# Gathering 4 of every 44 steps of an edge scan on TensorE with 0/1 matrices

### Which function is being tuned?

```python
N, C, E = 6250, 256, 200000          # nodes, channels, edges (dst is sorted)
res = layernorm(x)
h = batch_norm(res @ w1.T + b1, g1, bt1)
diff = h[src] - h[dst]
m = segment_max(diff, dst, N)        # 0 for a node without edges
hg = gelu(batch_norm(concat([h, m]) @ wg.T + bg, gg, btg))
x = x + batch_norm(hg @ w2.T + b2, g2, bt2) + res
# then x + the weighted sum over 8 experts of a three-layer network of layernorm(x)
```

### What does the change do?

The scan is regrouped: a round has 44 steps in eleven groups of four, with 35 rounds and 24 steps left over (1564 steps). In rounds 1 to 34, POOL gathers the first ten groups; the eleventh is gathered by TensorE. The row-major table is loaded back from HBM and kept in SBUF in a high and a low part (`zh`, `zl`, 49 blocks of 128 nodes). For each block a 0/1 matrix of 128 nodes by 4 x 128 edges says which edge reads which node: DVE builds 25 of the 49 by a comparison, ACT the other 24 in two passes (`Abs`, `Relu`). TensorE multiplies each by both parts, in 8 matmuls, and adds up over the blocks; ACT copies the result into the ring. The 0/1 matrices pass through seven slots. The source indices of the gathered steps are transposed once, stored to HBM, and broadcast to all partitions in each round.

`zT` no longer stays in SBUF: it goes to HBM, is split in parts beside the scan in pieces of 784 columns, as the expert weights are in pieces of 768, and is read back for the graph layer's product, which now runs behind the 34 rounds instead of inside the last 28. The scan step waits for its predecessor by a semaphore (`s_ch`) in place of a drain. The digit one-hots are made 46 columns a round in five parts instead of 27 in three. Semaphores used only at the beginning are cleared and used again.

```diff
-GRP = 6
-NG = 3
+GRP = 4
+NG = 11
 STEPS = GRP * NG
-ROUNDS = 87
-WIN = ROUNDS * STEPS
+ROUNDS = 35
+REST = 24
+WIN = ROUNDS * STEPS + REST
+PSLOT = STEPS - GRP
+PG = ROUNDS - 1
+SLOTS = 7
+NDVE = (NT + 1) // 2
+NACT = NT // 2
-HCOL = 27
+HCOL = 46
+HB = ((0, 10), (10, 19), (19, 28), (28, 37), (37, 46))
...
             def _(pool):
...
+                def gather(i, g):
+                    pool.wait_ge(s_st[g], 16 * i)
+                    pool.wait_ge(s_ch, STEPS * i - STEPS + GRP * (g + 1) + 1)
+                    wait(pool, s_stage, (NG - 1) * i - (NG - 1) + g + 1)
+                    for j in range(GRP):
+                        pool.indirect_dma_start(ring[:, g * GRP + j, :], None, ztab,
+                                                bass.IndirectOffsetOnAxis(ap=stage[:, g, j:j + 1], axis=0)).then_inc(s_g[g], 16)
+
                 with pool.Fori(1, ROUNDS) as i:
+                    for g in range(NG - 1):
+                        gather(i, g)
+                for g in range(REST // GRP):
+                    gather(ROUNDS, g)
...
             def _(act):
+                def result(i, par):
+                    act.wait_ge(s_st[NG - 1], 16 * i)
+                    act.wait_ge(s_ch, STEPS * i + GRP)
+                    wait(act, s_ohf, NT * i)
+                    act.activation(ring[:, PSLOT:STEPS, :].rearrange("p s n -> p (s n)"), banks(2 + 2 * par, 2),
+                                   ACT.Copy).then_inc(s_pe, 1)
+                def distance(i, par, nth, n):
...
+                        wait(act, s_ohf, NT * i + b - SLOTS + 1)
+                    act.activation(oh[:, b % SLOTS, :], ids[:, par, :], ACT.Abs, bias=nodeneg[:, b:b + 1]).then_inc(s_ab, 1)
+                def one_hot(i, n):
+                    b = 2 * n + 1
+                    wait(act, s_ab, NACT * i + n + 1)
+                    act.activation(oh[:, b % SLOTS, :], oh[:, b % SLOTS, :].bitcast(F32), ACT.Relu, bias=ones[:, 0:1],
+                                   scale=-1.0).then_inc(s_oha, 1)
+                def body(i, par, nth, piece):
+                    for g in range(NG - 1):
+                        index(i + 1, g)
+                        if g == 0 and not (isinstance(i, int) and i == 0):
+                            result(i, 1 - par)
+                        for n in range(NACT * g // (NG - 1), NACT * (g + 1) // (NG - 1)):
+                            distance(i, par, nth, n)
+                            if n:
+                                one_hot(i, n - 1)
+                        if g == 4 and piece is not None:
+                            high(piece)
+                    one_hot(i, NACT - 1)
...
             def _(dve):
-                def scan_group(i, g):
-                    for k in range(g * GRP, (g + 1) * GRP):
-                        wait(dve, s_g[k], 16 * i + 16)
...
-                        dve.drain()
+                def chain(i, k):
...
+                    if k % GRP == 0:
+                        if g == NG - 1 and not (fixed and i == 0):
+                            wait(dve, s_pe, i)
+                        else:
+                            wait(dve, s_g[g], 16 * GRP * i + 16 * GRP)
+                    if not (fixed and STEPS * i + k == 0):
+                        wait(dve, s_ch, STEPS * i + k)
...
+                    dve.scalar_tensor_tensor(out=ring[:, k, :], in0=ring[:, before, :],
+                                             scalar=pen[:, bass.ds(STEPS * i + k, 1)], in1=ring[:, k, :],
+                                             op0=ALU.add, op1=ALU.max).then_inc(s_ch, 1)
+                def one_hot(i, par, nth, n):
+                    b = 2 * n
...
+                        wait(dve, s_ohf, NT * i + b - SLOTS + 1)
+                    dve.tensor_tensor(oh[:, b % SLOTS, :], ids[:, par, :], nodef[:, b:b + 1].to_broadcast([P, 4 * P]),
+                                      ALU.is_equal).then_inc(s_ohd, 1)
+                def body(i, par, nth, piece):
+                    for k in range(STEPS):
+                        chain(i, k)
+                        for n in range(NDVE * k // STEPS, NDVE * (k + 1) // STEPS):
+                            one_hot(i, par, nth, n)
+                        if k % 9 == 4 and k // 9 < len(HB):
+                            digit_hots(i, k // 9)
...
+                        if k == 24 and piece is not None:
+                            low(piece)
...
             def _(pe):
+                def body(i, par, nth, piece):
...
+                        wait(pe, s_pe, i - 1)
+                    for b in range(NT):
+                        if b % 2 == 0:
+                            wait(pe, s_ohd, NDVE * i + b // 2 + 1)
+                        else:
+                            wait(pe, s_oha, NACT * i + b // 2 + 1)
...
+                        for s in range(4):
+                            o = ps[:, 2 + 2 * par + s // 2, s % 2 * C:(s % 2 + 1) * C]
+                            hot = oh[:, b % SLOTS, s * P:(s + 1) * P]
+                            pe.matmul(o, hot, zh[:, b, :], start=b == 0 and s % 2 == 0, stop=False, skip_group_check=True)
+                            r = pe.matmul(o, hot, zl[:, b, :], start=False, stop=b == NT - 1, skip_group_check=True)
+                        r.then_inc(s_ohf, 1)
+                        if b % 10 == 4:
+                            counts(i, b // 10)
```

More of the change, by code:

```diff
@@ L61 @@
 EW = 3 * KC * C
+PW = EW // 2
 STEPN = NE * (NT // TPC)
-assert NCH * TPC == NT and WIN * P >= E and HROUNDS * HCOL == WIN and HROUNDS < ROUNDS
+assert NCH * TPC == NT and WIN * P >= E and (P - 1) * WIN < E and PG * HCOL == WIN and PG % 2 == 0 and PG == 4 * NE + 2
 class Plan:
@@ L336, in store @@
                 def store(c, last):
+                    wait(sp, s_zc, 2 * c + 2)
+                    sp.dma_start(zT_d[:, :, bass.ds(c * CW, CW)], zc[:]).then_inc(s_zts, 16)
                     wait(sp, s_xr, c + 1)
@@ L419, in z_out @@
                     wait(act, s_zst, c + 1)
+                    wait(act, s_zts, 16 * c + 16)
                     for m in range(KC):
@@ L576, in _ @@
                 table(NCH - 1)
[L584 to L599, removed]
+        oh = plan.at("oh", [P, SLOTS, 4 * P], F32R, places["oh"])
+        ids = plan.at("ids", [P, 2, 4 * P], F32, places["ids"])
+        srcf = plan.at("srcf", [P, PG * 4], F32, places["part_hi"] + P * 4)
+        part = plan.at("part", [P, PIECE], F32, places["part"])
+        part_hi = plan.at("part_hi", [P, PIECE], F32R, places["part_hi"])
+        srcTs = plan.at("srcTs", [P, 2, P], F32, places["part"])
+        zh = plan.at("zh", [P, NT, C], F32R, places["gT"])
+        zl = plan.at("zl", [P, NT, C], F32R, places["gT"] + MAT)
+        w = sub(places["oh"], ("wa", KC * 512 * 4), ("wb", KC * 512 * 4), ("wah", KC * 512 * 4), ("wal", KC * 512 * 4),
+                ("zs", 3 * 2 * KC * HW * 4))
+        assert w["zs"] + 3 * 2 * KC * HW * 4 <= p2["io_lo"]
+        war = plan.at("war", [P, KC, 512], F32, w["wa"])
+        wbq = plan.at("wbq", [P, KC, 512], F32, w["wb"])
+        wah = plan.at("wah", [P, KC, 512], F32R, w["wah"])
+        wal = plan.at("wal", [P, KC, 512], F32R, w["wal"])
+        zs = plan.at("zs", [P, 3, 2, KC, HW], F32R, w["zs"])
+        w = sub(places["oh"], ("tailT", KC * P * 4), ("scan", KC * P * 4), ("fix", C * 4), ("rowx", 3 * P * 4))
         tailT = plan.at("tailT", [P, KC, P], F32, w["tailT"])
@@ L650, in _, with index @@
[L650 to L660, removed]
+                def index(i, g):
+                    wait(act, s_ch, STEPS * i - STEPS + GRP * (g + 1))
+                    act.activation(stage[:, g, :], src_i[:, bass.ds(STEPS * i + g * GRP, GRP)], ACT.Copy).then_inc(s_stage, 1)
@@ new lines, in one_hot, with high @@
+                def one_hot(i, n):
+                    b = 2 * n + 1
+                    wait(act, s_ab, NACT * i + n + 1)
+                    act.activation(oh[:, b % SLOTS, :], oh[:, b % SLOTS, :].bitcast(F32), ACT.Relu, bias=ones[:, 0:1],
+                                   scale=-1.0).then_inc(s_oha, 1)
+                def high(piece):
+                    wait(act, s_part, 16 * nth_piece(piece) + 16)
+                    n = PW if piece[2] else PIECE
+                    act.activation(part_hi[:, 0:n], part[:, 0:n], ACT.Copy).then_inc(s_xh, 1)
@@ new lines, in _ @@
+                bn_sqrt(act, KC, s_bnv, s_bsd, 1)
+                act.wait_ge(s_srcT, 1)
+                act.activation(srcTs[:, 0, :], ps[:, 6, 0:P], ACT.Copy)
+                act.activation(srcTs[0:PG * 4 - P, 1, :], ps[0:PG * 4 - P, 6, P:2 * P], ACT.Copy).then_inc(s_srcS, 1)
+                for c in range(NCH):
+                    act.wait_ge(s_zr[c], 16)
+                    act.activation(zh[:, c * TPC:(c + 1) * TPC, :], zl[:, c * TPC:(c + 1) * TPC, :].bitcast(F32), ACT.Copy).then_inc(s_zh, 1)
@@ L661, in _, with sums @@
+                two_rounds(act, body)
+                def sums(j):
+                    for m in range(GM):
+                        act.wait_ge(s_A, GM * j + m + 1)
```

(183 more changed lines are left out.)

180 lines of the change are left out of this document (101 added, 79 removed).

### What does the profiler show before the change?

The page is one execution under the profiler, slowest core; times in us unless marked ns, Lnnn a source line. Parts: engine busy times, 40 slices in busy tenths (PEclk is TensorE's granted clock), DMA queues, the critical chain, the costliest instruction groups (busy, mean ns, idle before and its releaser), DMA issues. The chain is left out here.

```text
span 3731.4 us, 34023 instructions
## 1 busy us (share of the span) xinstructions
PE 1325.2 (36%) x8531; PEld 1184.2 (32%) x8531; DVE 1853.6 (50%) x3329; ACT 779.8 (21%) x1035; POOL 1706.8 (46%) x1660
## 2 busy tenths in 40 slices
PE   5200000000000000000111111111878999999998
PEld 5100000000000000000111101011767999989898
DVE  6565455455545455454333333333775555555554
ACT  4200000000000000000010000000164555555554
POOL 3477766666666666666666665665310000000000
PEclk8655555555555555555555555555998999999999
DMA  6776545454545454454454554454103323332221
GB/s 218 252 249 225 190 160 174 157 176 157 169 156 171 162 169 164 165 170 155 160 178 165 177 177 161 166 173 151 51 7 125 122 101 110 118 119 105 106 106 73
DMA packets 166659, 567.88 MB, mean 152 GB/s; under 512 B 32576, under 2 KB 70294, under 8 KB 159412
## 3 DMA queue, kind: packets, MB, share of 16 engines
q1 hardware_dynamic: 88580, 353.19, 24.9%
q0 software_dynamic: 78000, 213.65, 19.5%
HBM read 323.09 MB, written 243.62 MB: 152 GB/s over the span
## 5 line engine op out<-in xcount | busy, mean ns | idle before, releaser
L634 POOL DMA_INDIRECT ring<-ztab,stage x1548 | 1588.8, 1026 | 835.1 <-issue 543.6
L724 DVE SCALAR_TENSOR_TENSOR ring<-ring,pen 128x256 f32<-128x256 f32 x1566 | 761.4, 486 | 1073.5 <-issue 817.4
L820 PE MATMUL ps<-oh_hi,oh_lo 128*128 128x49 bf16 x1566 | 93.0, 216 | 1563.4 <-DVE oh_hi L736 1123.9
L820 PEld LDWEIGHTS ps<-oh_hi,oh_lo 128*128 128x128 bf16 x1566 | 74.2, 116 | 1582.3 <-issue 1582.3
L643 ACT ACTIVATE stage<-src_i 128x6 int32 (+1 forms) x258 | 52.8, 207 | 2081.5 <-DVE ring L724 1579.2
L734 DVE TENSOR_TENSOR oh_lo<-lo,io_lo 128x1152 bf16<-128x1152 bf16 x174 | 237.6, 1366 | 178.8 <-issue 176.3
L1262 ACT ACTIVATE av<-ps,vecs 128x896 f32<-128x896 f32 x224 | 246.2, 1099 | 349.0 <-PE ps L189 349.0
L187 PE MATMUL ps<-hh,wah 128*128 128x448 f32 x112 | 54.8, 489 | 619.3 <-DVE hl L805 530.4
L187 PEld LDWEIGHTS ps<-hh,wah 128*128 128x128 f32 x112 | 29.3, 261 | 627.4 <-issue 624.5
L1374 DVE TENSOR_TENSOR h2l<-av,h2h 128x896 fp32r<-128x896 f32 x112 | 122.3, 1092 | 212.6 <-ACT h2h L1264 212.6
L1553 PE MATMUL ps<-fw,h2h 128*128 128x256 f32 x784 | 224.4, 286 | 3.3 <-DVE h2l L1374 3.3
(11 more groups left out here) (237 smaller groups left out, 2777.8 us busy)
## 6 DMA issues: line engine op xcount, KB each, us to landing
runs<-ring SPq DMA_DIRECT2D x261, 768.0 KB
fw<-wsp SPq DMA_DIRECT2D x56, 1536.0 KB, 6.5
ring<-ztab,stage POOLq DMA_INDIRECT x1548
res_d<-x_all SPq DMA_DIRECT2D x7, 896.0 KB, 7.5
ztab<-tabc SPq DMA_DIRECT2D x7, 896.0 KB, 4.2
y<-res_d SPq DMA_DIRECT2D x7, 896.0 KB, 6.8
xr<-in_Wx SPq DMA_DIRECT2D x1, 6144.0 KB, 25.1
wsp<-xh SPq DMA_DIRECT2D x8, 768.0 KB, 3.4
```

What stands on the lines that cost most here:

```text
L634: pool.indirect_dma_start(ring[:, k, :], None, ztab, bass.IndirectOffsetOnAxis(ap=stage[:, g, k - g * GRP:k - g * GRP + 1], axis=0)).then_ ...
L724: r = dve.scalar_tensor_tensor(out=ring[:, k, :], in0=ring[:, before, :], scalar=pen[:, bass.ds(STEPS * i + k, 1)], in1=ring[:, k, :], op0 ...
```

### How fast was the old version?

| | |
|---|---|
| median of 3 executions | 3722.35 us (3720.96 to 3735.33) |
| profiled execution: own time, span | 3733.16 us, 3731.4 us |
| mean granted TensorE clock | 0.668 of full speed |
| PE busy, share of span | 1325.2 us, 36% |
| DVE busy | 1853.6 us, 50% |
| ACT busy | 779.8 us, 21% |
| POOL busy | 1706.8 us, 46% |
| gathers in the stretch 1000 to 1700 us | 438 |
| granted clock, 300 to 1700 us | 0.50 |
| granted clock, 2760 to 3731 us | 0.98 |

### What did the forecast say?

POOL, DVE and TensorE, at 50 to 57 us, were to bound a 58 us round: 34 rounds 1970 us, plus 115 and 20, give a scan of about 2105 instead of 2580; 3722 - 475 = about 3245 us, range 3110 to 3430.

### Faster or slower?

New time over old: 1.103, so slower.

The kernel takes 4116.48 us (median of 10 executions, 4088.87 to 4130.67), the kernel before, timed beside it, 3730.3 us. The ratio is 1.103, with a 95% interval from 1.0999 to 1.1061. The profiled execution has a span of 4127.9 us, 396.5 us more than the profile before.

What follows compares the result with a forecast made beforehand.

Steps and rivals of the forecast that it cites:

- Three engines between 50 and 57 us give about 58 us a round: In the scan, POOL, DVE and TensorE, each nearly full, were to set a 58 us round; 34 rounds make 1970 us.
- The loads of TensorE and DVE: Per scan round: TensorE 47 us of matmuls, 50 with the counts; DVE 50 us, with some 4 to 8 of gaps.
- POOL's 40 gathers: POOL's gathers in a scan round of 44 steps, at 1.33 us each: 53 us.
- a deeper ring lets POOL run ahead: In the scan, eleven ring groups, before three, let POOL run almost a round ahead, so most of its waiting should go.
- Some 0.25 us a gather of POOL's waiting: In the scan before, about 0.25 us a step was waiting, mostly for index copies held up by a three-group ring.
- TensorE's half clock as the way to lose: TensorE staying at half clock in the scan: 94 us a round, about 4500 us whole; slower overall had chance 0.06.
- The ends: Around the scan's 34 rounds: the 68 steps behind and the sums add about 115 us, the start (table load, split) 20.

### Why was the prediction wrong?

The forecast was 3245 us, with a range of 3110 to 3430; measured were 4116.48.

**The main cause.** When POOL issues indirect gathers 1.26 us apart in long series (eight and twelve in a row are the commonest), the semaphore increments with which TensorE gives back the slots of the 0/1 matrices reach DVE and ACT late: 3.08 us after the matmul in the median where DVE stood waiting, 14.24 us at the longest, against 0.15 us with POOL's gathers left out. The change puts such a signal into every one of 49 blocks of a round, with seven slots between. DVE and ACT, which build the matrices, stop when no slot is free; DVE builds them in one order with the scan, so the scan stops too, and with it POOL. Only then do most of the late signals come (302 of the 358 recorded over 1 us late came after the last gather of a series). DVE loses 672 of 2200 us to late slots, about 25 us of each round of 80.5 (672 / 2200 x 80.5), and the round was forecast 22 us too short. The complete kernel with a memset of 0.36 us ahead of each of POOL's gathers takes 3660.62 us, 11% less than the changed kernel: POOL does more, and a round falls to 66.9 us. With rows of an eighth of the bytes the delays stay (median 3.35 us, 4152.69 us in all), so it is the pace of the gathers and not what they move.

**"Three engines between 50 and 57 us give about 58 us a round": the step that failed.** It takes the fullest engine's load as the round and puts the signals between the engines at nothing, without a reason. The loads of TensorE and DVE were right: with POOL's gathers left out and all else kept, a round took 53.6 us, with TensorE busy for 95% of the time and DVE for 85%. POOL's 40 gathers were forecast at 53 us. Together they take 80.5 us, which no sum over one engine shows. No run had prompt signals with POOL at its full pace, so whether 58 us could be reached is not shown.

**That a deeper ring lets POOL run ahead, and that most of its waiting goes: wrong.** POOL's mean interval between gathers rose from 1.58 to 2.0 us. Within a series it stayed 1.26 us, and that pace is what delays the signals on which the scan now depends; POOL then stands idle because the scan stands still.

**Some 0.25 us a gather of POOL's waiting was put down to index copies: incomplete.** In the trace of the kernel before, DVE was idle ahead of scan steps for 1073.5 us, most of it with no releaser that the profile shows. Between 400 and 2100 us, where a step stood waiting over 0.6 us and its gather was the 13th or later of a series, it began 12.05 us (median of 114) after the gather's last packet; among the first four of a series, 0.84 us (15 cases). This pairs packets with gathers by their order, so it is an indication and was not tested by a run. It was there to be read: a wait whose data had long landed.

**TensorE's half clock as the way to lose: slower it was, but not by this.** The forecast's slow case was a round of 94 us at half the clock. The granted clock was 0.82 to 0.85 in the scan, where it had been 0.50, so that case never came. In a third of the time from 400 to 2600 us TensorE did run at 1.2 GHz (0.21 us a matmul instead of 0.12); without gathers the clock was 0.98. Whether the stalls of 0.7 us an instruction bring the lower clock about is not shown: with half of the matmuls left out there were next to none of them, TensorE waited for slots, and the clock was lower still, 0.69 from 1000 to 1700 us. That run shows too that the matmuls as such are not the limit: it took 3902.92 us, only 5% less than the changed kernel.

**Late instructions were suspected and ruled out.** With TensorE's loop cut from two rounds to one, its 16 KB instruction packets vanished and the time stayed, 4121.56 us.

**The ends.** They are small beside the miss. The change costs 13 us ahead of the first step, where 20 were forecast, and 24 us behind the last; the 68 steps behind the 34 rounds take 73 us, where 115 were forecast for them and the sums.

### What carries over to other kernels?

A budget of busy time per engine holds only while the signals between the engines are prompt; a plan that adds a handshake every microsecond should first ask, in the trace before, whether waits end long after their cause. Where POOL gathers in long series, look for engines that stand idle with no releaser, and try slowing POOL by a few tenths of a microsecond per gather. An experiment that takes one engine's work out altogether shows at once whether the others are full or merely kept waiting.

### What did the runs show of the hardware?

- An indirect gather of 128 rows is issued each 1.26 us by POOL, with rows of 1 KB as with rows of 128 bytes.
- In long series at that pace, TensorE's semaphore increments arrive up to 14 us late in the changed kernel and up to 18 with half of the matmuls, in batches there (five within 0.24 us). Signals the other way were prompt: with half of the matmuls, TensorE began within 0.12 us of the DVE or ACT instruction that it waited for, in all 331 waits.
- Beside such series, from about the sixth gather on, TensorE itself falls to one instruction per 0.70 us: in 18% of the time from 400 to 2600 us, against none without gathers (400 to 1900 us) and 4% with gathers 1.6 us apart (400 to 2300 us). With an eighth of the bytes it is 18% as well. With half of the matmuls these stalls are all but gone and the signals are late all the same. What path gathers and signals share was not found out.
- With the wait for a landing after each group of four, TensorE's signals were prompt, and the wait cost POOL 3.7 us a group.
